# Eight more second-layer tiles ahead of the scale transposes

### What is the reference?

```python
# x: (4, 8192, 1024)
u = layernorm(x) @ W_in.T                   # 64 states
h = h * Abar + u_t * Bbar                   # scan over time, h0 = 0
x = x + (h * C_param) @ W_out.T
z = layernorm(x)
def bitlinear(x, w):                        # w quantized to -s, 0, s
    scale = 127 / max(|x| over the last axis)
    return (round(x * scale) / scale) @ quant(w).T
x = x + bitlinear(gelu(bitlinear(z, w1)), w2)   # 1024 -> 4096 -> 1024
```

### What was edited?

The second layer of tile `oi2` is cut in another place: 24 of its 32 tiles of the hidden axis are issued ahead of `te_btr`, and 8 behind it, where it was 16 and 16. Each tile is two matmuls of 128x128 by 128x512. `m2h` counts as before, so its third step now comes ahead of `te_btr`. No other engine's program differs.

```diff
@@ -852,10 +852,11 @@
                         te_k1sT(k_oi)
                 if has2:
                     te_mm2(oi2, range(0, 16))
+                    te_mm2(oi2, range(16, 24))
                 if has1:
                     te_btr(oi1, b)
                 if has2:
-                    te_mm2(oi2, range(16, 32))
+                    te_mm2(oi2, range(24, 32))
```

### What did one profiled run look like?

One profiled execution on the slowest core, in us unless ns is written; L12 is line 12 of the kernel. 1 busy time (PEld: TensorE's weight loads), 2 busy tenths in 40 slices (PEclk: granted clock), 3 DMA queues, 4 the chain that ended last, 5 costly groups with the idle time before them and its releaser, 6 DMA issues.

```text
span 2205.6 us, 33812 instructions; the slowest of 8 cores (2193.9 to 2205.6 us)
## 1 busy us (share of the span) xinstructions
PE 1272.6 (58%) x12248; PEld 890.2 (40%) x12248; DVE 1448.1 (66%) x2155; ACT 444.1 (20%) x682; POOL 218.1 (10%) x164
## 2 busy tenths in 40 slices
PE   0002222212221148778878887788787788788887
PEld 0001111111111146545655555555555565456563
DVE  3666555655556566776777777767777777777753
ACT  0002222211111022221222222222222222222210
POOL 0000000122112101000110011001100010001000
PEclk9999999999999988888988898889888998899998
DMA  4973444111111100100000001000000010001000
GB/s 132 297 263 123 137 143 134 39 57 57 58 52 45 38 1 21 39 11 30 29 22 30 11 30 39 11 30 18 32 30 11 30 39 11 30 11 40 11 21 20
DMA packets 30825, 120.15 MB, mean 54 GB/s; under 512 B 3972, under 2 KB 3972, under 8 KB 28612
## 3 DMA queue, kind: packets, MB, share of 16 engines
q1 hardware_dynamic: 15428, 56.63, 8.1%
q0 software_dynamic: 9712, 38.28, 4.9%
q10 hardware_dynamic: 5520, 23.07, 3.3%
HBM read 101.19 MB, written 16.78 MB: 53 GB/s over the span
## 4 chain that ended last, share of the span: by engine, by line
DVE 42%; PE 21%; DMA 16%; issue 8%; DVEq 4%; POOLq 4%; ACT 4%; ACTq 0%; SPq 0%; POOL 0%
PE pout L828 13%; DVE hred L634 10%; DMA vs<-w 8%; DMA xbT<-xo 4%; DMA xbT<-xh 3%; DVE TLblk L574 3%; POOLq L252 3%; DVE xn L591 2%; DVE TLblk L607 2%; DVE vs L568 2%; DVE x L507 2%; DVE TLblk L577 2%; DVE x L505 1%; PE pm1a L771 1%; ACT xnfm L358 1%
## 5 line engine op out<-in xcount | busy, mean ns | idle before, releaser
L828 PE MATMUL pout<-t2T,k 128*128 128x512 bf16 x2048 | 518.9, 418 | 4.1 <-DVEq L539 4.1
L771 PE MATMUL pm1b<-k1fm,t1T 128*128 128x128 bf16 x4096 | 288.9, 237 | 80.6 <-ACTq L339 80.6
L828 PEld LDWEIGHTS pout<-t2T,k 128*128 128x128 bf16 x2048 | 213.1, 106 | 288.2 <-issue 98.9
L771 PEld LDWEIGHTS pm1b<-k1fm,t1T 128*128 128x128 bf16 x4096 | 271.8, 108 | 84.9 <-issue 84.9
L771 PE MATMUL pm1a<-k1fm,t1T 128*128 128x128 bf16 x4096 | 252.7, 220 | 0.0
L657 DVE TENSOR_TENSOR vs<-h_sb,sc2bc 128x1024 f32<-128x1024 f32 x128 | 156.8, 1225 | 140.7 <-ACTq L368 75.0
L634 DVE TENSOR_REDUCE hred<-h_sb 128x128 f32<-128x4096 f32 x32 | 227.2, 7099 | 28.2 <-ACTq L339 22.4
L771 PEld LDWEIGHTS pm1a<-k1fm,t1T 128*128 128x128 bf16 x4096 | 235.9, 99 | 3.4 <-issue 0.3
L791 PE MATMUL pT<-identb,xn 128*128 128x128 bf16 x512 | 53.5, 268 | 244.7 <-DVEq L593 244.7
L732 PE MATMUL pT<-identb,k 128*128 128x128 bf16 x512 | 64.7, 306 | 192.3 <-DVEq L511 192.3
L250 POOL TENSOR_TENSOR xn<-xbT 128x1024 f32<-128x1024 f32 x64 | 121.0, 1890 | 373.1 <-DMA xbT<-xh 222.4
(11 more groups left out here) (153 smaller groups left out, 1234.8 us busy)
## 6 DMA issues: line engine op xcount, KB each, us to landing
xbT<-xh SPq DMA_DIRECT2D x16, 1024.0 KB, 5.0
xbT<-xo SPq DMA_DIRECT2D x16, 1024.0 KB, 5.6
out<-out_s POOLq DMA_DIRECT2D x32, 512.0 KB, 3.0
h_sb<-w SPq DMA_DIRECT2D x11, 1024.0 KB, 7.4
vs<-w ACTq DMA_DIRECT2D x11, 1024.0 KB, 7.4
vs<-w ACTq DMA_DIRECT2D x22, 512.0 KB, 3.6
h_sb<-w SPq DMA_DIRECT2D x21, 512.0 KB, 3.7
k<-w POOLq DMA_DIRECT2D x10, 1024.0 KB, 7.6
```

The costliest lines, as they stand in the source:

```text
L771: ti = t.matmul(reg, t1T[:, k * 4096 + m * 128:k * 4096 + (m + 1) * 128], k1fm[oi % 2][:, k * 128:(k + 1) * 128], start=(k == 0), stop=(k ...
L828: ti = t.matmul(pout[:, d * 512:(d + 1) * 512], k2[:, hk * 128:(hk + 1) * 128], t2T[:, hk * 1024 + d * 512:hk * 1024 + d * 512 + 512], sta ...
```

### How long did it take before?

| | before |
|---|---|
| median time | 2203.75 us (2203.67 to 2203.84, 2 runs) |
| profiled execution, its own time | 2207.12 us |
| its span on the slowest core | 2205.6 us (cores: 2193.9 to 2205.6) |
| VectorE busy | 1448.1 us, 66% |
| TensorE matmul busy | 1272.6 us, 58% |
| ScalarE busy | 444.1 us, 20% |
| GpSimd busy | 218.1 us, 10% |
| matmuls of the second layer, L828 | 2048, 518.9 us |
| matmuls of the first layer, L771 | 8192, 541.6 us in two groups |
| granted TensorE clock | 0.924 of full speed (mean of the core) |

### Did it help?

The edit saved 2.6% of the run time.

The changed kernel took 0.9738 of the time of the kernel before (95% interval 0.9709 to 0.9767). Eight runs of the changed kernel lie between 2145.68 and 2158.64 us; three more, in which one die had a lower granted clock and the time was 2189 to 2205 us, are left out.

A forecast was written before the change was run, and what follows sets the result against it. VectorE sets the period, about 45 us per tile. Per tile 0.62 + 1.34 + about 0.4 - 0.8 = 1.5 us gained, 47 us over 31 tiles: 2157 us; less 4 us of gain, 2161 us, 8 in 10 between 2149 and 2181.

The forecast's parts named there:

- Which waits go: VectorE's third and fourth quantization multiplies (L657) stop waiting for the output matmuls, 0.62 + 1.34 us per tile; u is ready too.
- The term for u: VectorE's evacuation of u (L627) no longer waits for the projection behind the output matmuls: about 0.4 us gained per tile.
- How late the maximum comes: Moved matmuls add 3.5 us before hred's transpose, where TensorE idled 2.67 us: maximum about 0.8 us later per tile.
- The 4 us taken off for new gaps: TensorE idles some 2.5 us before L753, slowing the group behind it (3.52 instead of 1.95 us): 4 us off the gain.
- The slack: Roughly 1.5 us before ScalarE's square roots; the lag behind the new gaps reaches VectorE only if this is used up.
- The way to the other side: New gaps bring half clock to first-layer and moved matmuls; transpose 2.5 us later, about 0.3 us lost per tile: 2213 us.

### Why the forecast had the direction right and the size too small

The forecast was 2161 us, 43 us less than before, with 8 chances in 10 for 2149 to 2181 us. The time fell by 57.8 us to 2148 us.

**The main cause, shown.** The gain comes from taking 16 matmuls out from behind the scale transposes (`te_btr`), where VectorE waits for TensorE in any case, and putting them into time in which TensorE stood idle while VectorE reduced h_sb. Leaving these 16 matmuls out, with the idle gap kept and the clock nearly as low as before (0.93 against 0.924), gave the whole gain: 0.9678 of the time, against 0.9738 with the change. Filling the gap with 16 other matmuls and moving nothing raised the clock to 0.95 and gave 0.9978. Releasing only the buffer, with TensorE's order kept, gave 0.9974.

**Which waits go: right, but put too high.** The forecast took the waits of the third and fourth quantization quarters (60.6 us in all) and the recurring wait for u to vanish together. They did: none and 7.8 us are left, and the 7.8 us are two waits that the kernel before had as well. It matters that both go. With the quarters freed alone, the wait for u grew from 21.4 to 72.2 us and the time fell by 0.26% only, since the transposes for the next projection stand behind the same 32 matmuls. The Trainium skill, in "TensorE: Matmul & The Clock Gate", section "What happens when you issue a matmul", says that only weight loads are pulled ahead and that matmuls stay in program order; the trace with the quarters freed alone agrees, with L791, the first of these transposes, at 1357.33 us, at the end of the 9.11 us of matmuls ahead of it. As a size the forecast took all of the listed idle time, 0.62 + 1.34 us per tile, 61 us in all. The four quarters became 51.7 us shorter: between two quarters that wait for nobody VectorE still stands about 0.14 us. This term was 9 us too large.

**The term for u: a little too large.** It was put at about 0.4 us per tile, 12 us in all. The forecast read one of the 30 waits as 3.9 us; two of them were, so that 21.4 - 7.8 = 13.6 us recurred in the other 28, 0.49 us each. Of this 0.24 us remains with nobody to wait for, so about 0.24 us per tile was gained, 5 us less in all than forecast.

**How late the maximum comes: the step that failed.** The forecast laid 3.5 us of matmuls on an idle gap of about 2.7 us and charged 0.8 us per tile, 25 us over 31 tiles. The gap was read a little large as well: without one wait of 10.7 us, the 84.7 us listed are 2.4 us in each of the other 31 tiles. The wait of VectorE (L638) behind TensorE's transpose of hred (L810), which brings the maximum, rose by 33.1 - 22.9 = 10.2 us, 0.33 us per tile, some 15 us less. The sum took the start of the second layer as fixed. It moved: in 21 of 28 tiles the last first-layer group took 1.95 us where it had taken 3.2 to 3.6 us in 26 of 28. In those tiles the wait at L638 is 0.70 us as before; in the other seven it is 1.3 to 1.7 us, as forecast for them, and in the last three tiles of the program 1.6 to 2.6 us. Filling the gap and moving nothing is the counter-test: there the group stayed slow in 26 of 28 tiles, and the wait rose by 24.4 us, 0.79 us per tile, just what the forecast had charged. The slow case shows it in TensorE's and VectorE's lines of the changed kernel:

```profile
1391.74 3.51 PE L771 MATMUL pm1b<-k1fm,t1T 128*128 128x128 bf16 x32 [2.54 <-ACTq L339]
1395.09 10.52 PE L828 MATMUL pout<-t2T,k 128*128 128x512 bf16 x48
1405.45 0.27 PE L810 MATMUL pmisc<-ident,hred 128*128 128x128 f32 x1
```

```profile
1405.83 0.29 DVE L638 TENSOR_REDUCE TLblk<-pmisc 128x1 f32<-128x128 f32 x1 [1.58 <-PE pmisc L810]
```

Here TensorE runs without a gap into L810 and VectorE waits 1.58 us.

**The faster broadcast: a term that was missing.** The wait for the broadcast scale fell by 7.5 us, for which the forecast had nothing. The broadcast's two matmuls (L816) took at most 0.52 us in 19 of 32 tiles, and 0.73 to 0.76 us in 29 of 32 before. So the clock has a share in the size, through this term and the one above. It is a side effect and not the source: the kernel that left the matmuls out was faster still, since it never delays the maximum (24.1 us of waiting behind the transpose of hred).

**The 4 us taken off for new gaps: 2 us too many.** TensorE now stands idle before L753, 52.4 us in all where it was 6.5 us. In 8 of the 28 tiles, behind 2.0 to 4.4 us of idle, the next first-layer group ran slow (2.8 to 3.6 us). The wait for the square root rose from 5.6 to 8.6 us, about 2 us net of shorter idle times at the same instruction. The slack held.

**A wait nobody forecast.** The wait for the loads of x (L568) fell from 22.1 to 15.2 us. Kernels as slow as the one before (filled gap: 14.0, four more tiles: 14.1 us) had it as short, so it is not put down to the change; what shortened it is not shown.

**The way to the other side: not here, but real.** The forecast named half-clock first-layer matmuls behind new gaps in every tile as what could undo the gain, at 2213 us. With 28 tiles ahead of the transposes it came about: idle 3.39 us before L753, a group of 3.62 us, 52.3 us of waiting for the square root, and 2214.29 us. At 24 tiles the gap was mostly 0.4 to 2.3 us, up to 3.4 us in a few tiles and 4.4 us in the first.

In sum the forecast had 43 us. The maximum's delay (15 us too much), the faster broadcast (7.5 us) and the 4 us taken off (2 us too many) add to that; the quarters (9 us) and u (5 us) take off. This makes 53 us, and 60 us with the wait for the loads. The time fell by 57.8 us and the span by 62.6 us. That the forecast came as near as 15 us is in part luck: it had 14 us too much in two terms and 24 us too little in three. It put 0.45 on a gain of over 2%, which is what came, and 0.51 on a change within 2%.

### What carries over to other kernels?

When an engine's program has a point at which a second engine always waits, count what stands behind that point and what idle time lies ahead of it, and move work across until the idle time is used up, not further. Here 8 tiles moved gave 2.6%, and 12 gave a loss of 0.3%. A wait that the profile puts down to a buffer is worth only as much as the next wait on the same engine's order leaves: follow both before freeing the buffer. And a listed wait of an engine is a little more than its removal brings: here 61 waits listed with 60.6 us gave 51.7 us.

### What did the hardware show that was not expected?

- The granted clock of TensorE rose from 0.924 to 0.952 with the change and to about 0.95 with the gap filled, with 2.6% gained in the first and 0.2% in the second. With eight tiles left out it was 0.93, and 3.2% were gained. The mean clock is no measure of a kernel that VectorE paces.
- A gap did not decide alone whether the matmuls behind it ran at half rate: the group behind 3.22 us of idle took 1.95 us in the changed kernel, and behind 2.55 us it took 3.52 us in the kernel before. What it went with was the number of matmuls behind the transposes, a tile earlier. With 32 there, the group took 1.95 us in 2 of 28 tiles, in the kernel before, with the gap ahead of the transposes filled, and with the quarters freed alone. With 16 there it did so in 21 of 28 tiles with the change and in 20 of 28 with eight tiles left out, and with 8 there in all 28. How the one brings about the other is left open.
- At a granted clock of 0.54, nearly all of it at the lower level (1.2 GHz), the 128x512 matmuls followed each other every 3.38/8 = 0.42 us. At a granted clock of 1.00, the full level (2.4 GHz), 32 of them took 7.07 us, 0.22 us each. The rows of the two kernels:

```profile
1396.12 3.38 PE L828 MATMUL pout<-t2T,k 128*128 128x512 bf16 x8
```

```profile
1332.93 7.07 PE L828 MATMUL pout<-t2T,k 128*128 128x512 bf16 x32
```

The first is of the kernel with four more tiles moved, the second of the one with the gap filled. The Trainium skill, in "TensorE: Matmul & The Clock Gate", section "Wait — 56ns, not 53.3ns?", gives 426.7 and 215.7 ns for these; the traces agree within 3%.
